# Softmax row scales by matmuls on a broadcast column, in place of a VectorE widening copy and transposes

**Profile.** How to read it: one execution, slowest core, us unless ns; L and a number is a source line. 1 busy time by engine, 2 the same in 40 slices (tenths; PEclk the granted TensorE clock), 3 DMA queues, 4 the chain that set the end, 5 groups by cost and what they waited for, 6 DMA issues and landing times.

```text
span 4866.4 us, 99192 instructions
## 1 busy us (share of the span) xinstructions
PE 3876.2 (80%) x30260; PEld 2335.1 (48%) x30260; DVE 2932.9 (60%) x6401; ACT 2636.9 (54%) x6550; POOL 1688.7 (35%) x1383
## 2 busy tenths in 40 slices
PE   2999999997588888645666664999999926888886
PEld 1455544553355555422222222677777624555554
DVE  2565565656577777533444443666666675777775
ACT  1555555554477777433333333666666615777764
POOL 0000000000687888433222222111111127888774
PEclk9999999998899999865555555999999968999998
DMA  3222222221111111118999999777777701111101
GB/s 119 87 79 83 79 86 80 80 82 42 53 26 25 25 26 24 33 66 319 384 386 384 379 385 368 267 270 249 276 252 267 264 11 51 25 26 26 24 23 31
DMA packets 374684, 701.03 MB, mean 144 GB/s; under 512 B 54180, under 2 KB 161016, under 8 KB 374568
## 3 DMA queue, kind: packets, MB, share of 16 engines
q1 hardware_dynamic: 330536, 565.25, 33.8%
q0 software_dynamic: 44032, 134.30, 7.5%
HBM read 336.53 MB, written 314.64 MB: 134 GB/s over the span
## 4 chain that ended last, share of the span: by engine, by line
PE 51%; DMA 13%; DVE 11%; issue 9%; POOL 7%; ACT 4%; SPq 2%; DVEq 1%; POOLq 0%; ACTq 0%
DMA rel_k<-b_stage_k 12%; PE ps L334 5%; PE ps L1469 5%; PE ps L342 5%; PE ps L353 5%; PE ps L1478 5%; PE ps L1460 3%; PE ps L1489 3%; DVE f_rs L1030 2%; POOL f_rn L760 2%; PE ps L868 2%; DVE f_rc L1027 2%; POOL f_rot L758 2%; PE ps L816 2%; PE ps L1359 2%
## 5 line engine op out<-in xcount | busy, mean ns | idle before, releaser
L1383 DVE COPY b_stage_k<-ps 128x640 f32<-128x640 f32 (+2 forms) x512 | 359.3, 722 | 466.3 <-DMA rel_k<-b_stage_k 407.1
L429 ACT ACTIVATE a_p<-a_s,a_min 128x512 f32<-128x512 f32 x512 | 366.0, 715 | 440.1 <-DVE a_min L473 440.1
L1380 ACT ACTIVATE b_stage_q<-ps 128x640 f32<-128x640 f32 (+2 forms) x512 | 315.8, 623 | 502.6 <-PE ps L1362 388.7
L473 DVE CUSTOM_DVE_ANT_0 a_s<-ps,a_table 128x512 f32<-128x512 f32 x512 | 333.5, 689 | 312.4 <-PE ps L334 309.9
L1539 ACT ACTIVATE c_p<-c_s,c_min 128x512 f32<-128x512 f32 x512 | 370.3, 723 | 273.9 <-PE ps L1478 164.4
L1359 PE MATMUL ps<-b_e,b_st_k 48*128 48x512 bf16 (+1 forms) x512 | 305.8, 597 | 259.4 <-DVE b_stage_k L1383 259.4
L1574 DVE CUSTOM_DVE_ANT_0 c_s<-ps,c_rq 128x512 f32<-128x512 f32 x512 | 352.9, 689 | 187.9 <-PE ps L1469 174.9
L188 POOL COPY y<-ln_rows 128x512 f32 x32 | 19.8, 619 | 1274.5 <-DVE ln_rows L180 1274.5
L951 ACT ACTIVATE f_p<-f_s,f_min 128x128 f32<-128x128 f32 x1024 | 396.2, 390 | 90.4 <-DVE f_min L1016 90.0
L758 POOL TENSOR_TENSOR f_rot<-f_rc,f_rs 128x1024 f32<-128x1024 f32 x128 | 302.8, 2365 | 257.7 <-DVE f_rs L1030 257.4
L760 POOL TENSOR_TENSOR f_rn<-f_ss,f_power 128x16 f32<-128x16 f32 x128 | 373.9, 2921 | 14.9 <-DVE f_ss L1039 1.2
(11 more groups left out here) (173 smaller groups left out, 9162.8 us busy)
## 6 DMA issues: line engine op xcount, KB each, us to landing
rel_q<-b_stage_q SPq DMA_DIRECT2D x64, 1280.0 KB, 7.7
rel_k<-b_stage_k SPq DMA_DIRECT2D x64, 1280.0 KB, 7.9
c_rq<-rel_q SPq DMA_DIRECT2D x64, 1024.0 KB, 7.2
c_rk<-rel_k POOLq DMA_DIRECT2D x64, 1024.0 KB, 11.4
a_table<-skew_bias SPq DMA_DIRECT2D x64, 896.0 KB, 4.6
f_vb<-f_v SPq DMA_DIRECT2D x256, 128.0 KB, 2.3
rel_k<-b_stage_k SPq DMA_DIRECT2D x32, 1024.0 KB, 9.3
rel_q<-b_stage_q SPq DMA_DIRECT2D x32, 1024.0 KB, 5.3
```

Of the source, the lines that this page charges most:

```text
L429: nc.scalar.activation(a_p[:, lt % 2, h, :], a_s[:, lt % 2, h, :], ACT.Exp, bias=a_min[:, lt % 2, h:h + 1], scale=-1.0, accum_out=a_sum[:, ...
L1383: moves_b1(dve, 1, lambda out, src: nc.vector.tensor_copy(out, src))
```

**Starting point.**

| what | value |
|---|---|
| time, median of three | 4868.09 us (4863.93 to 4868.83) |
| the profiled execution: its own time, its span | 4868.09 us, 4866.4 us |
| TensorE matmuls (PE) busy | 3876.2 us (80%), 30260 instructions |
| VectorE (DVE) busy | 2932.9 us (60%) |
| ScalarE (ACT) busy | 2636.9 us (54%) |
| widening copy, stage A (L481) | 64 times, median 427 ns, first at 129.3, last at 1181.2 us |
| transposes of it, stage A (L365) | 256, median 273 ns each, overlapping |
| widening copy, stage C (L1582) | 32 times, median 427 ns, first at 3077.8, last at 3926.0 us |
| transposes of it, stage C (L1497) | 128, median 273 ns each, overlapping |

**Computes.**

```python
x = x + attn_a(_layernorm(x))      # stage A: 8 x 512 tokens, 16 heads of 64
x = x + ffn(_layernorm(x))         # two layers of windowed attention and a gated MLP
x = x + attn_b(_layernorm(x))      # stage C: the attention of this block, 16 heads of 8
x = x + ffn(_layernorm(x))

# in attn_a
scores = einsum('bhqd,bhkd->bhqk', q, k) + position_bias
attn_weights = softmax(scores, axis=-1)
attn_out = einsum('bhqk,bhkd->bhqd', attn_weights, v)
return attn_out.transpose(0, 2, 1, 3).reshape(b, s, H * DK) @ Wo

# in attn_b
scores = (scores + rel_q + rel_k) / sqrt(D)
probs = softmax(scores, axis=-1)
ctx = einsum('bhqk,bhkd->bhqd', probs, v)
h = ctx @ Wo + bo + hidden_states
```

**Patch.** In both stages the widening copy of VectorE goes, with its tile and its semaphore. TensorE now waits for the reciprocal itself. In place of four transposes it issues, for each 128 queries and each head, one matmul: the stationary operand is that head's column of reciprocals broadcast over the head's output partitions (64 in stage A, 32 in stage C), the moving operand is the 128 x 128 identity, and the output goes to that head's group of PSUM partitions. That is 8 matmuls per unit in stage A and 16 in stage C.

```diff
         def row_scales(u, par, busy):

-            pe.wait_ge(a_rwide_done, u + 1)
+            pe.wait_ge(a_rsum_done, u + 1)
...
             for lt in range(LT):
-                last = nc.tensor.transpose(ps[:, K_BANK, lt * P:(lt + 1) * P], a_rwide[:, lt * P:(lt + 1) * P],
-                                           ident[:, :])
+                for h in range(2):
+                    c = lt * 2 + h
+                    last = nc.tensor.matmul(ps[64 * h:64 * h + 64, K_BANK, lt * P:(lt + 1) * P],
+                                            a_rsum[:, par, c:c + 1].broadcast_to([P, DK]), ident[:, :],
+                                            start=True, stop=True)
             last.then_inc(a_scale_full, 1)
...
             nc.vector.reciprocal(a_rsum[:, par, :], a_sum[:, par, :]).then_inc(a_rsum_done, 1)
-            dve.wait_ge(a_rsum_done, u + 1)
-            nc.vector.tensor_copy(a_rwide[:, :].rearrange("p (a m) -> p a m", a=2 * LT),
-                                  a_rsum[:, par, :].unsqueeze(2).broadcast_to([P, 2 * LT, DK])).then_inc(a_rwide_done, 1)
...
         def row_scales(u, q):
-            pe.wait_ge(c_rwide_done, u + 1)
+            pe.wait_ge(c_inverted, u + 1)
             pe.wait_ge(c_y_added, u + 1)
             for lt in range(LT):
-                last = nc.tensor.transpose(ps[:, 7, lt * P:(lt + 1) * P], c_rwide[:, lt * P:(lt + 1) * P], ident[:, :])
+                for h in range(QB):
+                    a = lt * QB + h
+                    last = nc.tensor.matmul(ps[32 * h:32 * h + 32, 7, lt * P:(lt + 1) * P],
+                                            c_rsum[:, q, a:a + 1].broadcast_to([P, 32]), ident[:, :],
+                                            start=True, stop=True)
             last.then_inc(c_scale_full, 1)
...
             nc.vector.reciprocal(c_rsum[:, q, :], c_sum[:, q, :]).then_inc(c_inverted, 1)
-            dve.wait_ge(c_inverted, u + 1)
-            nc.vector.tensor_copy(c_rwide[:, :].rearrange("p (a m) -> p a m", a=TILES),
-                                  c_rsum[:, q, :].unsqueeze(2).broadcast_to([P, TILES, 32])).then_inc(c_rwide_done, 1)
```

More of the change, by code:

```diff
@@ L227, in program @@
     a_rsum = sb("a_rsum", [P, 2, LT * 2])
-    a_rwide = sb("a_rwide", [P, SEQ])
     a_scale = sb("a_scale", [P, SEQ])
@@ L243, in program @@
     a_pv, a_rsum_done, a_oT_moved = starting("a_pv", 2 * LT), sem("a_rsum_done"), starting("a_oT_moved", 2)
-    a_rwide_done = sem("a_rwide_done")
     a_q_full, a_q_moved, a_k_full, a_k_moved = sem("a_q_full"), sem("a_q_moved"), sem("a_k_full"), sem("a_k_moved")
@@ L1396, in program @@
     c_rsum = sbs("c_rsum", [P, 2, 16])
-    c_rwide = sbs("c_rwide", [P, SEQ])
     c_scale = sbs("c_scale", [P, SEQ])
@@ L1406, in program @@
     c_pv, c_inverted, c_oT_moved = starting("c_pv", 8), sem("c_inverted"), starting("c_oT_moved", 2)
-    c_rwide_done = sem("c_rwide_done")
     c_scale_full, c_scale_moved = sem("c_scale_full"), starting("c_scale_moved", 1)
```

**Estimate beforehand.** TensorE was taken to bound stages A and C. About 0.5 us more in each of 96 units, 49 us, became 41 us at 0.43 us net, giving 4909 us, between 4893 and 4928 us.

**Outcome.** New time over old: 1.0092, so slower.

The changed kernel takes 4911.51 us (median, 4908.68 to 4913.51) against 4866.86 us of the kernel before (median of four): 44.65 us slower, a ratio of 1.0092 with a 95% interval of 1.0075 to 1.0109. The profiled execution took 4912.15 us, with a span of 4910.4 us.

A forecast was written before the change was run, and what follows sets the result against it.

The forecast's parts named there:

- TensorE bounds both stages: Stages A and C: matmuls busy 1054.57 of 1055 us and 852.76 of 855 us, so TensorE's gain or loss counts fully.
- The lost VectorE copy is worth nothing: The 0.43 us copy dropped in 96 units ends no wait; rival, copy on the path: 4827 us, chance of faster 0.04.
- The scales cost about 0.5 us more per unit: Narrow matmuls replacing transposes: about 1.0 us against 0.49 us in stage A, 1.02 us in stage C; 49 us over 96 units.
- Column groups run side by side: Stage A: the two heads' half-width matmuls overlap; if not, sixteen instructions take 1.98 us and stage A alone loses 95 us.
- The step that missed: Scales follow a value product with the same column groups, so some 0.1 us per unit returns: 0.43 us net, 41 us.

**Why the prediction was right.**

The change made the kernel 44.65 us slower, 4866.86 to 4911.51 us. The main cause is that the row scales, which were four float32 transposes per unit on TensorE, became float32 matmuls, which hold TensorE twice as long, in two stages whose pace TensorE sets: stage A (the first attention, 64 units) and stage C (the last attention, 32 units). With nothing changed but that, the operation of the same four full-width blocks per unit, the kernel lost 46.2 us.

- **TensorE bounds both stages.** The prediction said so because its matmul side is busy for 1054.57 of 1055 us in stage A and 852.76 of 855 us in stage C. It held: the two stages grew by 30.5 and 14.0 us, together 44.5 us, and TensorE stayed as full as it was (1085.57 of 1086 us, 867.50 of 870 us). The granted clock is 1.00 in both stages, before and after, so no part of the difference there is clock.
- **The lost VectorE copy is worth nothing.** 96 copies of 0.43 us are 41 us of VectorE time. With them put back, unread, both stages stayed within 0.1 us of the changed kernel. VectorE turned the saved time into waiting for scores.
- **The scales cost about 0.5 us more per unit.** The prediction expected about 1.0 us in place of 0.49 us, from neighbouring groups of the trace. After the change the scales take 0.97 and 0.99 us. Four full-width matmuls in their place take 1.00 us, so the narrow blocks cost what the full ones do, although there are two or four times as many.
- **Column groups run side by side.** This was the step with the largest risk: without it the prediction put the loss of stage A alone at 95 us. The half-width instructions of the two heads start in pairs, 7 ns apart, one pair every 0.11 us. With the order changed so that neighbours write the same 64 columns, the same instructions took 1.46 in place of 0.97 us per unit and the stage 31.3 us more. That is about half of what the prediction's 1.98 us gives (1.0 us per unit more), because the middle eight of the sixteen still overlapped in that order (55 ns apart, the four at either end 109 ns). From the 109 ns between instructions that run alone, and 0.20 us from the last to the next group, an estimate for sixteen without any overlap is 15 x 0.109 + 0.20 = 1.84 us, so the price itself was near.
- **The step that missed: 0.1 us per unit comes back.** The prediction took 0.43 us per unit as net, because the scales now follow a value product in the same column groups. The return is there (the value product's stretch fell from 1.01 to 0.91 us in stage A and from 1.01 to 0.90 us in stage C), but the group behind the scales, which used to follow transposes of its own full width, pays for it. In stage A that is the output projection, 0.99 to 1.09 us; in stage C it is a group of transposes, 0.53 to 0.59 us. The net is 0.48 us in stage A, where all of it went again, and 0.44 us in stage C. The sum is 44.5 us where 41 us was forecast. That 0.43 us lies so near to stage C's 0.44 us is partly luck, as only one side of the scales was looked at.

The single starts say the same in another way. Eight pairs (stage A) or eight rounds of four (stage C), 109 ns apart, take 0.44 us more than four transposes 109 ns apart. The step from narrow to full width costs 0.10 us ahead of the first full-width instruction, wherever it lies, and behind that one 0.10 us if it is a matmul and 0.055 us if it is a transpose. Before, transposes stood behind that step in both stages. After, in stage A matmuls do, 0.05 us more, and in stage C transposes still do. This gives 0.48 and 0.44 us. The price of 1.09 us for a full-width group right behind a value product, against 0.99 us behind transposes, already stood in the trace of the kernel before.

The Trainium skill, TensorEngine Tiling (Array Packing), Key Properties, says that changing the tiling mode drains TensorE, and that different tiles can load and multiply in parallel. The trace agrees with both: the last half-width instruction stands 0.20 us ahead of the first full-width one, where a pair stands 0.11 us ahead of the next, and the two heads' instructions start 7 ns apart. The Trainium skill, FP8 and Floating Point Precision, TensorE Precision Notes, says that true float32 takes four passes through the array. No run here shows passes; the trace shows such a matmul as two instructions 0.11 us apart, and four of them as 1.00 us against 0.49 us for four float32 transposes.

Open: whether a narrow transpose, one instruction each, on a broadcast column would have been free was not tried. The Trainium skill, TensorEngine Tiling (Array Packing), Feature Incompatibilities, says that column tiling excludes transpose mode for float32; no run here shows it. Why the second full-width instruction comes later behind a matmul than behind a transpose is open too.

**What to carry to other kernels.**

When a helper moves from one engine to another, look at the stretch: in one where TensorE is busy for all but 0.4 of 1055 us, a VectorE copy that is saved is worth nothing and the time that TensorE gains is paid in full. A float32 transpose against the identity and a float32 matmul against the identity give the same kind of result here, but the matmul held TensorE twice as long. Price narrow blocks by a neighbouring group of the same form in the trace and keep neighbours in different column groups. Read a group's cost together with the groups on both sides of it: a change of form that leaves one side comes back on the other, at a price that depends on what stands behind it (here 0.10 us for a matmul and 0.055 us for a transpose, on top of 0.10 us ahead).

**What the runs showed of the hardware.**

At full clock, with 128 moving columns in float32, the trace shows about the same distance from start to start whatever the width. It is 109 ns from one full-width transpose to the next and 112 ns from one instruction of a full-width matmul to the next ((1.06 - 0.275) / 7). It is 109 ns for a half-width instruction with no neighbour in the other half, for a pair of halves 7 ns apart, and for a round of four quarters, so that sixteen halves start 51 ns apart on average ((1.04 - 0.27) / 15) and thirty-two quarters 25 ns ((1.06 - 0.27) / 31). With 512 moving columns a pair of halves took 0.43 us (512.60 to 513.03 in the changed kernel), about four times as long: here the distance follows the moving columns.

With the heads one after the other, the middle eight of sixteen still started 55 ns apart and the four at either end 109 ns, so the order decides how much overlaps. If the two chains of starts are the two heads, the second head began when three instructions of the first were still to come. The step from narrow to full width cost 0.10 us ahead of the first full-width instruction and 0.10 us (matmul) or 0.055 us (transpose) behind it. The stationary operand read as one broadcast element shows no extra cost against the value product of the same form: rounds of four start 109 ns apart with it and without it.
